# Laying queries and keys for window attention in 9 transfers per image instead of 18

## What was changed

The columns of the query and of the key weights are put in another order on the host: within each, row `2 d + hq` of the product belongs to pair `hq`, with the pair's first head in the first half and its second in the other. So a run of rows holds both pairs, and one transfer writes both: 3 pieces of queries of 64 rows and 6 of keys of 32 rows per image. Queries and keys are permuted alike, so the products are the same. The first image's queries are laid by transfers too, and VectorE's six copies go. The order of steps is unchanged.

```diff
-    LAID = 16 * (2 * 3 + HEADS * 3)
+    LAID = 16 * (3 + 2 * 3)
...
-    Q_COPIES = {0: "high", 2: "high", 1: "low"}
-    Q_LAID = 2 + 2 * len(Q_COPIES)
...
-        engine.wait_ge(laid, LAID * n - 16 * 2 * len(Q_COPIES))
-        if n == 1:
-            engine.wait_ge(net.vector_set, Q_LAID)
+        engine.wait_ge(laid, LAID * n)
...
-            for hq in range(2):
-                for part in q_parts if not first(n) else ():
-                    sp.dma_start(qg[2 * HD * part:2 * HD * part + 2 * HD, p, hq, :],
-                                 src[2 * HD * hq:2 * HD * hq + 2 * HD, :]).then_inc(laid, 16)
-                for a in range(2):
-                    head = C + HD * (2 * hq + a)
-                    for part in k_parts:
-                        to = 2 * HD * part + HD * a
-                        sp.dma_start(km[to:to + HD, p, hq, a, :], src[head:head + HD, :]).then_inc(laid, 16)
+            for part in q_parts:
+                sp.dma_start(qg[2 * HD * part:2 * HD * part + 2 * HD, p], src[0:C, :]).then_inc(laid, 16)
+            for a in range(2):
+                pair = C + 2 * HD * a
+                for part in k_parts:
+                    to = 2 * HD * part + HD * a
+                    sp.dma_start(km[to:to + HD, p, :, a, :], src[pair:pair + 2 * HD, :]).then_inc(laid, 16)
...
-                if first(n):
-                    for part, name in Q_COPIES.items():
-                        if name == "low":
-                            dve.wait_ge(low_taken, 1)
-                        for hq in range(2):
-                            nc.vector.tensor_copy(
-                                qg[2 * HD * part:2 * HD * part + 2 * HD, p, hq, :],
-                                (high if name == "high" else low)[2 * HD * hq:2 * HD * hq + 2 * HD, :],
-                            ).then_inc(net.vector_set, 1)
...
-    put("qk", 0, conv(0, "qkv_w"), conv(0, "qkv_b"))
+    by_pair = np.arange(2 * HD) // 2 + 2 * HD * (np.arange(2 * HD) % 2)
+    by_pair = np.concatenate([by_pair, by_pair + HD])
+    columns = np.arange(3 * C)
+    columns[C:2 * C] = C + by_pair
+    columns[0:C] = by_pair
+    put("qk", 0, conv(0, "qkv_w")[:, columns], conv(0, "qkv_b")[columns])
```

## What the kernel has to compute

```python
h = _ln(x, ln1_g, ln1_b)
h = jnp.roll(h, (-s, -s), axis=(1, 2))
win = _window_partition(h, w)            # windows of 64 tokens
qkv = win @ qkv_w + qkv_b
q, k, v = jnp.split(qkv, 3, axis=-1)
q = q.reshape(nB, N, nh, hd)             # nh = 4 heads, hd = 16
k = k.reshape(nB, N, nh, hd)
...
attn = jnp.einsum('bnhd,bmhd->bhnm', q, k) * hd ** (-0.5)
attn = attn + bias + mask
attn = softmax(attn, axis=-1)
```

## Where the time went without the edit

| what | value |
|---|---|
| time, median of 3 runs | 403.42 us |
| the profiled execution's own time | 400.28 us |
| its span on the slowest core | 398.5 us |
| TensorE busy | 309.2 us (78%) |
| VectorE busy | 305.2 us (77%) |
| ScalarE busy | 283.9 us (71%) |
| GpSimd busy | 243.3 us (61%) |
| share of SyncE's queue in the chain that ended last | 3% |

### Its profile

How to read it: one execution, slowest core, us unless ns; L and a number is a source line. 1 busy time by engine, 2 the same in 40 slices (tenths; PEclk the granted TensorE clock), 3 DMA queues, 4 the chain that set the end, 5 groups by cost and what they waited for, 6 DMA issues and landing times.

```text
span 398.5 us, 10398 instructions; the slowest of 8 cores (395.1 to 398.5 us)
## 1 busy us (share of the span) xinstructions
PE 309.2 (78%) x4296; PEld 221.1 (55%) x4296; DVE 305.2 (77%) x572; ACT 283.9 (71%) x479; POOL 243.3 (61%) x189
## 2 busy tenths in 40 slices
PE   0479698696784677899999965679979999987561
PEld 0346455464652545586866953248877878883210
DVE  6698758767768466767768786998888888778896
ACT  1446468959567287979789743538878897978995
POOL 7634345053776759648670183313579989998774
PEclk9999869889897589999999995879999999999997
DMA  7613340211010030201010100001000000000001
GB/s 167 142 40 87 70 112 24 58 54 50 7 56 2 0 81 2 79 3 26 2 28 2 30 15 0 13 15 28 16 2 15 3 16 3 2 4 0 30 26 53
DMA packets 8265, 13.57 MB, mean 34 GB/s; under 512 B 2420, under 2 KB 3769, under 8 KB 8218
## 3 DMA queue, kind: packets, MB, share of 16 engines
q1 hardware_dynamic: 6188, 8.15, 8.4%
q10 hardware_dynamic: 2030, 4.76, 4.4%
HBM read 6.74 MB, written 1.05 MB: 20 GB/s over the span
## 4 chain that ended last, share of the span: by engine, by line
PE 41%; DVE 20%; ACT 15%; POOL 8%; issue 5%; DMA 5%; SPq 3%; ACTq 0%; DVEq 0%
ACT f_mixed_s L2109 6%; PE banks L1172 4%; PE banks L1876 3%; PE banks L1878 3%; POOL work_rstd L104 3%; PE banks L1849 3%; DMA staged<-in_experts_dram 2%; POOL work_hl L125 2%; PE banks L139 2%; DVE bl_gll L582 2%; SPq L486 2%; DVE a_nmax L1705 2%; PE banks L896 2%; PE banks L1158 2%; DVE held L85 2%
## 5 line engine op out<-in xcount | busy, mean ns | idle before, releaser
L104 POOL TENSOR_TENSOR work_rstd<-work_ss,nhalf 128x8 f32<-128x8 f32 x28 | 50.2, 1792 | 58.2 <-DVE work_ss L98 58.1
L1778 POOL TENSOR_TENSOR a_prl<-a_pr,a_prh 128x896 f16<-128x896 f32 x32 | 60.2, 1898 | 27.1 <-ACT a_prh L1759 27.1
L1705 DVE TENSOR_REDUCE a_nmax<-banks 128x1 f16<-128x1024 f32 x32 | 39.2, 1224 | 5.1 <-PE banks L1849 4.0
L1754 ACT ACTIVATE a_pr<-banks 128x1024 f32<-128x1024 f32 x32 | 32.3, 1020 | 9.2 <-PE banks L1878 8.4
L1102 ACT ACTIVATE a_ex<-banks,shift 128x1024 f32<-128x1024 f32 x32 | 34.7, 1106 | 5.2 <-PE banks L1159 5.1
L1876 PE MATMUL banks<-a_qx,a_kh 128*128 128x128 f16 x256 | 32.0, 222 | 0.3 <-DVE a_qm L1709 0.3
L92 ACT ACTIVATE work_sq<-held 128x512 f32<-128x512 f32 x28 | 17.6, 628 | 20.4 <-DVE held L85 9.9
L1878 PE MATMUL banks<-a_qm,a_kl 128*128 128x128 f16 x256 | 32.0, 222 | 0.0
L125 POOL TENSOR_TENSOR work_hl<-work_xn,work_hl 128x504 f16<-128x504 f32 (+1 forms) x18 | 21.7, 1204 | 16.7 <-ACT work_hl L117 16.7
L1759 ACT ACTIVATE a_prh<-a_pr 128x896 f16<-128x896 f32 x32 | 29.6, 949 | 0.4
L1067 DVE TENSOR_TENSOR a_exl<-a_ex,a_exh 128x1024 f16<-128x1024 f32 x20 | 25.3, 1286 | 3.5 <-ACT a_exh L1109 3.4
(11 more groups left out here) (281 smaller groups left out, 1155.0 us busy)
## 6 DMA issues: line engine op xcount, KB each, us to landing
staged<-in_experts_dram ACTq DMA_DIRECT2D x8, 256.0 KB, 3.8
staged<-in_experts_dram ACTq DMA_DIRECT2D x4, 512.0 KB, 3.6
tokens<-in_x_dram SPq DMA_DIRECT2D x4, 256.0 KB, 6.9
bl_km<-qk_high SPq DMA_DIRECT2D x32, 32.0 KB, 2.0
a_xTb<-work_xT SPq DMA_DIRECT2D x8, 128.0 KB, 2.4
out_dram<-tokens SPq DMA_DIRECT2D x4, 256.0 KB, 2.2
bl_qg<-qk_high SPq DMA_DIRECT2D x12, 64.0 KB, 2.0
bl_km<-qk_low SPq DMA_DIRECT2D x16, 32.0 KB, 2.0
```

The lines of the kernel that those rows point to most:

```text
L104: nc.gpsimd.tensor_tensor(w["rstd"], w["ss"], nhalf, ALU.pow).then_inc(ln["rstd"], 1)
L1705: nc.vector.tensor_reduce(nmax[:, g, C:C + 1], ps_a, AX.X, ALU.max, negate=True).then_inc(maxed, 1)
L1754: nc.scalar.activation(pr[:, g % RING], ps_s[:, g % 2], ACT.Exp).then_inc(exped, 1)
L1778: nc.gpsimd.tensor_tensor(prl[:, r], pr[:, r, 0:P * SPLIT], prh[:, r], ALU.subtract).then_inc(low, 1)
```

## On the chip

Change in run time: -1.0%.

The kernel after the change took 398.49 us (median) against 402.6 us for the kernel before in the same comparison. The ratio is 0.990, with a 95% interval of 0.988 to 0.993, so 4.0 us less (402.6 x 0.0099), between 2.9 and 5.0 us.

The account below looks back on a forecast made before the run. Bound twice by the laying of queries and keys. Queue and copies together give 3.7 us on ScalarE, of which VectorE's order lets 2.7 us pass to the end: 400.7 us, range 398.3 to 403.2.

Parts of the forecast that it names:

- The main cause: Second image's laying on SyncE's queue: last transfer lands near 37 to 38 us, not 44.8, so ScalarE's 2.50 us wait vanishes.
- Issue time is one of count: SyncE's queue: doubled transfers still issue in about 0.63 us each, judged from a 128 KB copy's 0.55 us.
- The rival that would have made the kernel slower: SyncE's queue: issue time goes with a transfer's rows, queries 1.2 us, keys 0.6 to 1.2; about 405.5 us; chance of slower 0.09.
- The landing: Time from issue to landing of the doubled query and key transfers: 0.4 us added.
- The copies' share: Without six VectorE copies, its turn at 26.32 us and all behind it run some 1.2 us sooner.
- what passes on from the cut: VectorE's cut of the third image lets only 2.7 us pass; later stages inherit that, about a microsecond either way.

## Afterwards

### Why the prediction was right

The predicted time was 400.7 us with a range of 398.3 to 403.2, and faster the likeliest; the measured median is 398.49 us, inside the range by 0.2 us only. Of the 2.2 us between forecast and result, 0.8 come from the base: the forecast started from 403.42 us for the kernel before, which took 402.6 in the comparison. The rest is the gain, 4.0 us where 2.7 was forecast. The mechanism held as far as VectorE's cut of the third image; the size of what follows from it did not.

**The main cause** was named: ScalarE waited 2.50 us, before it could round the third image's queries and keys, until SyncE's queue had laid the second image's. With half as many transfers that wait is gone. With the second image alone laid in 18 halves again the kernel took 400.99 us, 2.5 us more than the 398.49 us of after, and the wait was back (1.5 to 2.3 us over the cores). With the third and fourth images laid in 18 halves each it took 398.40 us. So what pays is the shorter queue of the second image, and nothing is paid for the number of transfers by itself.

**Issue time is one of count.** The prediction took 0.55 us from a 128 KB copy elsewhere in the trace and held that doubled transfers cost no more to issue. They took 0.59 us, as the old ones did. The rival that would have made the kernel slower, issue time going with the rows of a transfer, falls with that. Some issues do take longer: four of the second image's took 3.79 us on one core where 2.5 is usual, with no effect that could be seen.

**The landing was mis-sized.** An addition of 0.4 us to the time from issue to landing was expected; the median went from 2.0 to about 3.1 us. It cost nothing here, as the last transfer of the second image lands by some 38 us, ahead of the third image's rounding at 39.82, and TensorE did not idle before the first score product either. Bytes do not explain it: 64 KB took 2.0 us in the old layout and 3.1 in the new one, and a 128 KB copy elsewhere takes 2.3. The Trainium skill, page "DMA: Bandwidth & Descriptors", section on the anatomy of one DMA, gives for the GpSimd path a fixed 2.0 us plus the bytes at 436 GB/s. The 2.0 us of the old transfers, though issued by SyncE, are near that. For 64 KB more the same rule would add an estimated 0.15 us, and the new transfers added 1.1 us, so here the measurement decides.

**The copies' share was right.** The prediction gave 1.2 us to VectorE's six copies, which delayed its work on the second image. ScalarE's rounding of that image came 1.4 us earlier after their removal; with the copies put back, for their time alone, it was 1.4 us later again and the kernel took 399.71 us, 1.2 more, though that difference is not clear of noise. With both the copies and the second image in 18 transfers it took 402.26 us, 1.3 us above the kernel with the 18 transfers alone, and this difference is clear of noise. It is not to be told from the kernel before (402.8 us on that chip, ratio 0.998, interval 0.996 to 1.0005), so the two causes account for all but about 0.5 us.

**The step that failed is what passes on from the cut.** The prediction let 2.7 us pass at VectorE's cut of the third image's low half and carried exactly that to the end, with a microsecond either way. The cut came 2.85 us earlier, so this term was well sized. But TensorE, which waits for that cut, had its idle time shortened from 3.43 to 1.15 us (core 0), and its granted clock, 0.50 (1.2 GHz) for most of 8 us behind the long idle time, stayed at 1.00 on half the cores. From there to the fourth image's rounding a core at full clock needs 15.5 us and one whose clock fell 18.0 to 18.1, in the same execution of the same program. The mean shrank by 1.6 us, so the lead grew from 2.85 to 4.4 us. This second term was missing from the sum. That it comes from the clock rests on this comparison of cores; no run changed the clock alone. The Trainium skill, page "TensorE: Matmul & The Clock Gate", section "What's actually happening", says that an idle TensorE drops to 1.2 GHz and a busy one returns to 2.4. The kernel before agrees: behind the long idle time its clock fell on all eight cores and came back to 1.00 while TensorE worked. Behind 1.15 us of idle time the traces show both levels, 15 cores of 24 at full clock and 9 not.

**Part is given back.** In the profiled executions 2.2 us of the 4.9 us lead were lost inside the third layer's attention: from its first exponential to its last it took 81.2 us before and 83.4 after. The granted clock from 200 to 250 us was 0.90 or more on six cores of before (0.86 and 0.76 on the others) and 0.76 to 0.80 on all eight of after. Over many executions the slowest core kept 4.0 us, so how much of the final gain is the second term cannot be told, and the result lies inside the range partly by luck: 402.6 less 4.9 us would be 397.7 (an estimate), below the range's 398.3, and the prediction did not see this loss either. Why the clock falls more there was not isolated: with the copies and the 18 transfers both back it was 0.78 to 0.90, with the copies back alone 0.76 to 0.80, and with the third and fourth images in 18 transfers 0.76 on six cores and 0.90 on two.

### What to carry to other kernels

Look for the buffer that a transfer queue must empty before the next tile may be written: there the number of issues counts, at 0.6 to 0.7 us each here, and a layout chosen on the host (here the order of weight columns) can merge two transfers into one. Where no engine waits for the queue, merging brings nothing: 18 more transfers there left the time at 398.40 us. A wait that also leaves TensorE idle can cost more than its length (2.5 us for one of 1.5 to 2.3), as the matrix work behind it may run at half clock, so a saving at such a place should carry a term for it.

### What the runs showed that was not expected

- The new transfers (64 and 128 KB, two rows into each partition) took about 3.1 us to land where the old ones (32 and 64 KB, one row) took 2.0, at equal issue time (0.59 us). The layout and not the bytes is the likelier reason, as 64 KB took either time, but no run isolates it.
- Within one execution of one program four cores kept the full clock from 45 to 60 us and four did not, at a price of 2.6 us each (15.5 and 18.0 to 18.1 us for the same work), with the same 1.15 us of idle time ahead.
- One profiled execution can hide most of a change of 1%: the two compared here differ by 1.8 us in mean span, many executions by 3.6 us.
